# A decoder layer on one core: the first group's preparation in another order, with fewer transfers

**Profile.** The page is one execution under the profiler, slowest core; times in us unless marked ns, Lnnn a source line. Parts: engine busy times, 40 slices in busy tenths (PEclk is TensorE's granted clock), DMA queues, the critical chain, the costliest instruction groups (busy, mean ns, idle before and its releaser), DMA issues.

```text
span 3014.7 us, 68202 instructions
## 1 busy us (share of the span) xinstructions
PE 2856.2 (95%) x28800; PEld 2563.7 (85%) x28800; DVE 1836.1 (61%) x3289; ACT 1504.3 (50%) x3202; POOL 1488.5 (49%) x1261
## 2 busy tenths in 40 slices
PE   3899999999999999999999989999999999999997
PEld 3888888788788888888888879999999999999986
DVE  4565566566566666666666665655555556555566
ACT  4455455555555556665555544543334444333344
POOL 5567666666666666666666662121213312121124
PEclk8999999999999999999999999999999999999999
DMA  4223133132232423122222222111112111111001
GB/s 153 62 80 91 56 86 85 56 92 69 74 101 82 135 78 84 54 80 77 83 62 73 72 87 62 33 46 33 46 32 57 53 32 42 37 46 32 29 18 56
DMA packets 108874, 197.98 MB, mean 66 GB/s; under 512 B 25112, under 2 KB 35608, under 8 KB 108568
## 3 DMA queue, kind: packets, MB, share of 16 engines
q1 hardware_dynamic: 88856, 154.81, 18.2%
q10 hardware_dynamic: 17664, 34.61, 3.5%
q0 software_dynamic: 2048, 4.20, 0.5%
HBM read 176.78 MB, written 16.78 MB: 64 GB/s over the span
## 4 chain that ended last, share of the span: by engine, by line
PE 57%; DVE 25%; ACT 7%; issue 7%; POOL 2%; DMA 1%; ACTq 1%; SPq 1%; DVEq 0%; POOLq 0%
PE big L1689 24%; PE bank L1689 13%; PE bank L1781 12%; DVE nmx L1303 7%; DVE P L1309 5%; PE big L1781 4%; DVE xacc L1331 3%; DVE rall L1325 3%; DVE qTl L1298 2%; ACT qTh L844 2%; PE big L1761 2%; ACT P L889 2%; ACT pth L898 1%; ACT oTh L904 1%; ACTq L909 1%
## 5 line engine op out<-in xcount | busy, mean ns | idle before, releaser
L726 POOL TENSOR_TENSOR ptl<-P,pth 128x576 fp32r<-128x576 f32 x512 | 724.5, 1434 | 228.3 <-ACT pth L898 227.6
L889 ACT ACTIVATE P<-big,nmx 128x576 f32<-128x576 f32 x512 | 379.2, 741 | 322.5 <-DVE nmx L1303 319.9
L1781 PE MATMUL bank<-pth,vh 32*128 32x256 f32 x2304 | 382.4, 299 | 61.0 <-issue 30.8
L1309 DVE STREAM_TRANSPOSE P<-P 128x576 f32<-128x576 f32 x512 | 386.4, 764 | 72.1 <-ACT P L889 71.2
L1781 PE MATMUL bank<-pth,vl 32*128 32x256 f32 x2304 | 378.3, 295 | 5.6 <-issue 5.6
L1781 PE MATMUL bank<-ptl,vh 32*128 32x256 f32 x2304 | 375.9, 294 | 4.0 <-issue 4.0
L1303 DVE TENSOR_REDUCE nmx<-big 128x1 f32<-128x576 f32 x512 | 376.7, 746 | 3.2 <-PE big L1761 1.7
L898 ACT ACTIVATE pth<-P 128x576 fp32r<-128x576 f32 x512 | 347.3, 681 | 48.2 <-DVE P L1309 46.7
L1781 PE MATMUL big<-pth,vh 32*128 32x256 f32 x2304 | 360.8, 301 | 5.7 <-issue 5.2
L1781 PE MATMUL big<-pth,vl 32*128 32x256 f32 x2304 | 354.4, 294 | 5.4 <-issue 5.4
L1781 PE MATMUL big<-ptl,vh 32*128 32x256 f32 x2304 | 352.8, 294 | 2.5 <-issue 2.4
(11 more groups left out here) (282 smaller groups left out, 9168.8 us busy)
## 6 DMA issues: line engine op xcount, KB each, us to landing
rall<-kept_r ACTq DMA_DIRECT2D x64, 512.0 KB
raw<-in_wo SPq DMA_DIRECT2D x64, 256.0 KB, 2.8
raw<-in_wq SPq DMA_DIRECT2D x62, 256.0 KB, 2.8
raw<-in_xWq SPq DMA_DIRECT2D x33, 256.0 KB, 2.8
raw<-in_xWo SPq DMA_DIRECT2D x32, 256.0 KB, 2.7
rawb<-in_xWo SPq DMA_DIRECT2D x32, 256.0 KB, 2.7
rawb<-in_xWq SPq DMA_DIRECT2D x31, 256.0 KB, 2.8
vh<-kept_vh SPq DMA_DIRECT2D x28, 224.0 KB, 4.0
```

Source lines behind the costliest of these rows:

```text
L726: pool.tensor_tensor(third_columns(ptl, i), blocks_of(i), f(third_columns(pth, i)), ALU.subtract).then_inc(p_low(i), 1)
L889: act.activation(P[:, i % PSLOTS, :].rearrange("p (k n) -> p k n", k=2), ps_s[i % 2][:, :, 0:HALF], ACT.Exp, bias=nmx[:, i % 8:i % 8 + 1], ...
L1309: dve.transpose(P[:, i % PSLOTS, :], P[:, i % PSLOTS, :]).then_inc(p_turned(i), 1)
L1781: m = pe.matmul(ps_o[a][:, 0:256], v[r, s, :], p[r, lo:hi + 1:hi - lo, b, :, :], start=first, stop=final)
```

**Timings so far.**

| | before |
|---|---|
| median of 3 runs (lowest, highest) | 3016.63 us (3015.26, 3017.02) |
| time of the profiled execution | 3016.53 us |
| its span in the profile | 3014.7 us |
| TensorE matmuls busy | 2856.2 us, 95% |
| VectorE, ScalarE, GpSimd busy | 1836.1 us (61%), 1504.3 us (50%), 1488.5 us (49%) |
| mean granted TensorE clock | 0.978 of full speed |
| TensorE busy from 0 to 40 us | 0.00, 3.19, 8.50, 6.30 us in each 10 us |
| TensorE busy from 40 to 80 us | 7.98, 2.00, 0.00, 1.67 us in each 10 us |
| granted clock from 40 to 80 us | 0.83, 0.75, 0.50, 0.50 |

**Computes.**

```python
q = (x @ wq.T).reshape(b, l, NH, HD)            # 32 sequences of 64 tokens, 32 heads of 128
k = (x @ wk.T).reshape(b, l, NKV, HD)           # 8 key-value heads
v = (x @ wv.T).reshape(b, l, NKV, HD)
q = apply_rope(q, freqs_cos, freqs_sin)
k = apply_rope(k, freqs_cos, freqs_sin)
k_sel = k_cache[block_idx].reshape(-1, NKV, HD)
v_sel = v_cache[block_idx].reshape(-1, NKV, HD)
k_full = jnp.concatenate([k_sel, k[0]], axis=0)  # 512 + 64 = 576 keys, for all sequences
v_full = jnp.concatenate([v_sel, v[0]], axis=0)
...
scores = jnp.einsum('bhld,bhtd->bhlt', qh, k_full) / math.sqrt(HD)
out = jnp.einsum('bhlt,bhtd->bhld', jax.nn.softmax(scores, axis=-1), v_full)
...
x = _layernorm(x + _L0_attn_ref(x, ...))
x = _layernorm(x + _L0_xattn_ref(x, ctx_4096, ...))
x = _layernorm(x + _L0_ffn_ref(x, ...))
```

**Modification.** The constants of the rotation come from the host as one array and by one load, and the block indices as one laid-out array by one load. The low halves of the first eight tiles of x are all VectorE's. The new values of group 0 are computed one step earlier (`task(-2)`), and ScalarE and GpSimd split the gathered values of group 0 earlier in their order. The sync engine stores the gathered values of group 0 and loads them back before it loads further weights and `xacc`; the new values follow, and the keys are kept last. The stores and loads of values take one transfer where they took two or four, with another order of blocks in `kept_v`, for which `block_of` picks the matching block of the probabilities. The declarations of the one new signal, `out_n`, are left out below.

```diff
 
+def block_of(b):
+
+    return 4 * (b % 4) + b // 4 if b < 16 else b
+
+
 def out_bank(k, t):
...
     if k == -2:
+        return [("vn", 0)]
+    if k == -1:
         return []
-    if k == -1:
-        return [("vn", 0)]
     g, c = divmod(k, 4)
...
 
-def decoder_kernel(nc, xt, x, ctxt, fcos, fsin, wq_v, wk_v, wv_v, wo_v, k_cache, v_cache, block_idx,
+def decoder_kernel(nc, xt, x, ctxt, rope, wq_v, wk_v, wv_v, wo_v, k_cache, v_cache, block_idx,
                    wq2_v, bqk_in, wkv2_v, wo2_v, xbo, fw_v, fb, fa_v, fB, fp, out):
...
             rall = sb("rall", [128, 8, 128], F32, one)
-            cosb = sb("cosb", [128, 64], F32, one)
-            sinb = sb("sinb", [128, 64], F32, one)
-            ccol = sb("ccol", [128, 2], F32, one)
+            turns = sb("turns", [128, 130], F32, one)
+            cosb, sinb, ccol = turns[:, 0:64], turns[:, 64:128], turns[:, 128:130]
             cs2 = sb("cs2", [128, 1], F32, one)
...
         def low_on_dve(kind, n):
-            return (kind == "wo2" and n % 2 == 1) or (kind == "x" and n % 2 == 0) or (kind, n) == ("wq", 0)
+            return (kind == "wo2" and n % 2 == 1) or (kind == "x" and (n < HT or n % 2 == 0)) or (kind, n) == ("wq", 0)
...
                     for dst, src in ((vh, kept_v[0]), (vl, kept_v[1])):
-                        for a in range(4):
-                            sp.dma_start(f(dst[32 * a:32 * a + 32, s:s + m, :]),
-                                         src[n % G][:, b:b + m, :]).then_inc(sem(event), 16)
+                        sp.dma_start(f(dst[:, s:s + m, :]), src[n % G][:, b:b + m, :].unsqueeze(0).to_broadcast(
+                            [4, 32, m, 128])).then_inc(sem(event), 16)
                     b += m
...
                 gate.wait_ge(s_done, 32 * (n - 1))
+                gate.wait_ge(out_kv, n % G)
                 for dst, src in ((kTh, kept_k[0]), (kTl, kept_k[1])):
...
                 for dst, src in ((kept_v[0], krot), (kept_v[1], rkv)):
-                    for a in range(4):
-                        sp.dma_start(dst[g][:, a:16:4, :], src[32 * a:32 * a + 32, :, :]).then_inc(out_v(("v", g)), 16)
-
-            def keep_new(g):
+                    sp.dma_start(dst[g][:, 0:16, :].rearrange("i (a j) d -> a i (j d)", a=4),
+                                 src[:, :, :].rearrange("p j d -> p (j d)")).then_inc(out_v(("v", g)), 16)
+
+            def keep_new_values(g):
+                gate.wait_ge(tile_lo, ("vn", g))
+                for dst, src in ((kept_v[0], vnh), (kept_v[1], vnl)):
+                    sp.dma_start(dst[g][:, 16:18, :].rearrange("i a d -> a i d"), f(src[:, :])).then_inc(out_n(g), 16)
+                gate.wait_ge(out_v, ("v", g))
+                gate.wait_ge(out_n, g)
+
+            def keep_keys(g):
                 gate.wait_ge(tile_lo, ("kT", g))
...
                 for dst, src in ((kept_k[0], kTh), (kept_k[1], kTl)):
-                    sp.dma_start(dst[g], f(src[:, g % 2, :])).then_inc(out_kv(("k", g)), 16)
-                gate.wait_ge(tile_lo, ("vn", g))
-                for dst, src in ((kept_v[0], vnh), (kept_v[1], vnl)):
-                    for a in range(2):
-                        sp.dma_start(dst[g][:, 16 + a, :], f(src[32 * a:32 * a + 32, :])).then_inc(out_kv(g), 16)
-                gate.wait_ge(out_v, ("v", g))
-                gate.wait_ge(out_kv, g)
-
-            for a in range(4):
-                sp.dma_start(bidx[32 * a:32 * a + 32, :], bi[a:a + 1, :].to_broadcast([32, 4]),
-                             allow_slow_non_contiguous=True).then_inc(in_idx("blocks"), 16)
+                    sp.dma_start(dst[g], f(src[:, g % 2, :])).then_inc(out_kv(g), 16)
+
+            sp.dma_start(bidx[:, :], block_idx).then_inc(in_idx("blocks"), 16)
             for a in FIRST[:5]:
                 load(*a)
-            sp.dma_start(cosb[:, :], fcos.to_broadcast([128, 64])).then_inc(in_cst("cos"), 16)
-            sp.dma_start(sinb[:, :], fsin.to_broadcast([128, 64])).then_inc(in_cst("sin"), 16)
-            for i, v in enumerate((fcos, fsin)):
-                sp.dma_start(
-                    ccol[:, i:i + 1], v.rearrange("a (d o) -> (a d) o", o=1).unsqueeze(1).to_broadcast([64, 2, 1]),
-                    allow_slow_non_contiguous=True).then_inc(in_cst("all"), 16)
+            sp.dma_start(turns[:, :], rope).then_inc(in_cst("all"), 16)
             for a in FIRST[5:10]:
                 load(*a)
+            for i in (10, 11):
+                wait_split(gate, *FIRST[i - 10])
+                load(*FIRST[i])
             at = 0
...
                 at += 1
-            for i in (10, 11):
-                wait_split(gate, *FIRST[i - 10])
-                load(*FIRST[i])
             sp.dma_start(bqk[:, :], bqk_in).then_inc(in_bqk("bqk"), 16)
...
                 end_of_next = first_of_next + (sum(len(a) for a in PLAN[k + 1]) if k + 1 in PLAN else 0)
-                while at < min(end_of_next, first_of_next + 3):
+                fresh = g + 1 if c == 2 and 0 <= g < G - 1 else None
+                if k == -1:
+                    keep_values(0)
+                    gate.wait_ge(out_v, ("v", 0))
+                    load_values(0, 0, 16, in_va, 0)
+                while at < min(end_of_next, first_of_next + (2 if k == -1 else 3)):
                     load_one(at)
                     at += 1
-                fresh = 0 if k == -1 else g + 1 if c == 2 and 0 <= g < G - 1 else None
-                if fresh is not None:
-                    keep_values(fresh)
                 if k == -1:
+                    keep_new_values(0)
+                    load_values(0, 16, 18, in_vb, 0)
                     for a in FIRST:
...
                         load_x(p, 0)
+                    keep_keys(0)
+                if fresh is not None:
+                    keep_values(fresh)
                 while at < end_of_next:
...
                 if fresh is not None:
-                    keep_new(fresh)
-                if k == -1:
-                    early_values(0)
-                    late_values(0)
-                elif c == 2 and g < 15:
+                    keep_new_values(fresh)
+                if c == 2 and 0 <= g < 15:
                     early_values(g + 1)
+                if fresh is not None:
+                    keep_keys(fresh)
                 if c == 3 and G - 2 <= g < 14:
...
                     gather_v(g + 1)
+                if k == -1 or (0 <= g < G - 1 and c == 2):
+                    values_low(g + 1)
                 for a in early:
                     weight_low(*a)
-                if k == -1 or (0 <= g < G - 1 and c == 2):
-                    values_low(g + 1)
                 if real(k + 1):
...
                 if g >= 1:
-                    gate.wait_ge(out_kv, g - 1)
+                    gate.wait_ge(out_n, g - 1)
                 act.activation(vnh[:, :], ps_o[2][0:64, 0:128], ACT.Copy).then_inc(tile_hi(("vn", g)), 1)
...
                     split_high(act, gate, *a)
-                if k == -1 or (0 <= g < G - 1 and c == 2):
+                if 0 <= g < G - 1 and c == 2:
                     values_hi(g + 1)
...
                     turned_hi(8 * (k + 2) + 1)
+                if k == -2:
+                    values_hi(0)
                 if after:
...
                 gate.wait_ge(in_cst, "all")
-                dve.tensor_scalar(cosb[:, :], cosb[:, :], SCALE, None, ALU.mult).then_inc(prep("cos"), 1)
-                dve.tensor_scalar(sinb[:, :], sinb[:, :], SCALE, None, ALU.mult).then_inc(prep("sin"), 1)
-                dve.tensor_tensor(ccol[:, :], ccol[:, :], ccol[:, :], ALU.mult).then_inc(prep("squares"), 1)
+                dve.tensor_scalar(cosb, cosb, SCALE, None, ALU.mult).then_inc(prep("cos"), 1)
+                dve.tensor_scalar(sinb, sinb, SCALE, None, ALU.mult).then_inc(prep("sin"), 1)
+                dve.tensor_tensor(ccol, ccol, ccol, ALU.mult).then_inc(prep("squares"), 1)
                 gate.wait_ge(prep, "squares")
...
                 dst = krot[:, :, :].rearrange("p b (d o) -> p b d o", o=2)
-                cb = cosb[:, :].unsqueeze(1).to_broadcast([128, 4, 64])
-                sn = sinb[:, :].unsqueeze(1).to_broadcast([128, 4, 64])
+                cb = cosb.unsqueeze(1).to_broadcast([128, 4, 64])
+                sn = sinb.unsqueeze(1).to_broadcast([128, 4, 64])
                 for o in range(2):
...
                             first, final = b == 0 and j == 0, b == KB - 1 and j == 2
-                            m = pe.matmul(ps_o[a][:, 0:256], v[r, s, :], p[r, lo:hi + 1:hi - lo, b, :, :], start=first,
+                            m = pe.matmul(ps_o[a][:, 0:256], v[r, s, :], p[r, lo:hi + 1:hi - lo, block_of(b), :, :], start=first,
                                           stop=final)
...
     fa = a['L0_ffn_A'].transpose(1, 0, 2).reshape(4, 128, 128).transpose(1, 0, 2).reshape(128, 512)
-    laid = [('xt', _blocks(x)), ('x', a['x']), ('ctxt', _blocks(c)), ('cos', a['L0_attn_freqs_cos']),
```

(14 more changed lines are left out.)

**After the run.** The kernel now needs 4.2% more time.

| | before | changed |
|---|---|---|
| median (lowest, highest), 8 runs each | 3016.15 us (3013.87, 3019.69) | 3143.32 us (3137.52, 3151.34) |
| ratio, with its 95% interval | | 1.0422 (1.0408 to 1.0435): slower |
| span of the profiled execution | 3014.7 us | 3145.7 us |
| TensorE matmuls busy | 2856.2 us, 95% | 2861.1 us, 91% |
| mean granted TensorE clock | 0.978 | 0.958 |

A forecast was written before the change was run, and what follows sets the result against it. The prediction held the kernel bound, where the change acts, by values in flight before the first values product. It summed 3016.6 - 28 (that product sooner) + 2 (GpSimd's hidden work returning) to about 2990 us, range 2983 to 3000.

The forecast's parts named there:

- That values in flight bound the start, and that the old order of stores, x and keys held them up: Before the first values product at 78.33 us: TensorE idles 25.34 us for data, with stores and reloads issued late.
- some 2 us are given back later: Beside the first group's output: work GpSimd hid in the wait now stands there, returning about 2 us.
- That reloads would take as long as before, in fewer transfers: First group: stores at about 38 us, reload until 47; later groups: one short wait lost or gained, nothing counted.
- That the new values would be back by 49 us: First group: new values, brought a quarter-group forward and stored ahead of x and keys, are back by 49 us.
- The forecast first product at 49 to 51 us: TensorE's first product of probabilities and values comes at 49 to 51 us, 28 us sooner than 78.33.
- the forecast gain of 26 us: Whole kernel: 28 us sooner at the first values product, less about 2 us returned, from 3016.6 to about 2990 us.
- The other side: At 15 later reloads: one broadcast load slower than four, 4 us each, 60 against 26, thus 3050 us; slower 0.03.

**Why the prediction was wrong.**

The forecast was 2990 us, 26 us less than the kernel before; the changed kernel took 3143.32 us, 127 us more.

**The main cause.** The change loads each head's values back by one transfer whose source is a broadcast of 4 by 32 rows. Such a transfer moves at the rate of 4 of the 16 DMA engines. In the changed kernel the DMA share (the mean busy share of the 16) is 0.25 to 0.26 with 104 to 106 GB/s from 675 to 681 us, where TensorE comes to wait for such a load, and TensorE waits 141.8 us in 15 places where it had waited 3.5 us in one. With only this load put into four transfers of 32 rows again, the changed kernel takes 3005.92 us instead of 3143.32; with only this load added, the kernel before takes 3160.88 us instead of 3012.32.

**Why 4 engines.** The broadcast of 2 by 32 rows ran at a share of 0.12 to 0.13 and 52 to 54 GB/s, half of that of 4 by 32, and took 3479.86 us: 337 us more. At 105 GB/s the 2.36 MB of a reload (18 blocks of 64 KB, high and low) take 22.5 us and at 53 GB/s 44.5, by which 15 reloads should lose 330 us; TensorE's waits for values grew by 306.0 us, from 141.8 to 447.8, and the first values product came 23.2 us later. The same load as one transfer from four copies in DRAM, 128 rows outermost, brought the time to 2999.08 us. Nor does it take a broadcast: the changed kernel's stores of the cache values are none, have an outermost dimension of 4, and show 0.25 to 0.26 from 40 to 44 us. So it is the outermost dimension, not size, count, order or the broadcast as such. The Trainium skill, "DMA: Bandwidth & Descriptors", section "Why a DMA increments its semaphore by 16 and not by 1", states this rule: the engines used are the largest number up to 16 that divides the slowest dimension (other than 1) of both sides. The traces agree, with shares of 0.25 to 0.26, 0.12 to 0.13, 0.97 to 1.05 and 0.91 to 1.03 for outermost dimensions of 4, 2, 32 and 128.

**Step by step.**
- *That values in flight bound the start, and that the old order of stores, x and keys held them up:* right as far as the runs show. With values stored and loaded ahead of x, in parts, the kernel took 3002.95 us beside 3015.14, and the first values product came at 66.33 us instead of 78.33. That this gain comes from the order, and not from the shorter load of constants or the low halves taken from GpSimd, was only argued: no run separates them, but in that kernel the values' low halves were done no sooner (40.09 us for 39.81), while their stores were issued at 40.18 instead of 46.96. Whether some 2 us are given back later, as forecast for work that GpSimd had hidden in the wait, stays open. By the medians all 12 us arrive at the end, by the two profiled executions 8.1, and the runs of this variant spread over 10 us.
- *That reloads would take as long as before, in fewer transfers:* the step that failed. The sum took the merged transfers as free: it let the first reload end about 9 us after the stores and counted nothing for the later ones, whose waits grew by 138.3 us. In the changed kernel the two stores were issued at 36.38 us and the reload that waits for them only at 45.09, since their outermost dimension is 4 as well (DMA share 0.25 to 0.26 from 40 to 44 us). That reload came 7.5 us after the issue of the stores had ended; with four transfers each it came 1.3 us after. The second part of the reload, forecast back by 49 us, was issued by 81.97: it waited for the new values' stores, which stood behind 2 MB of narrow loads. With only the loads in four transfers, it was issued by 66.12 us.
- *That the new values would be back by 49 us:* wrong even without the narrow transfers. With all values moved in parts, the new values' stores were issued by 52.21 us but landed 7.7 us later, behind 2 MB of reloads that had been put ahead of them, and only then could their own reload start. In the kernel before they took 8.9 us behind 2 MB of x (issued by 55.29, reload from 64.21): the new order put one load of 2 MB in the place of another. The forecast first product at 49 to 51 us came at 66.33. So the forecast gain of 26 us was mis-sized: without the merged transfers the rest of the change gives 12.
- *The other side, that one broadcast transfer delivers more slowly than four did, at 4 us for each of 15 reloads, 3050 us:* the right outcome, without the reason, sized at 4 us where 138.3 us over 15 waits make 9.2 us each, and all slower outcomes together were given 3 chances in 100. No row spoke for or against it; what could be read was the shape in the diff, a leading 4 in place of 32 rows.

**Where 131 us of span lie.** 9.0 us at the first values product, 138.3 us in later waits for values, less 16.8 us of small waits that these presumably swallow. The clock adds next to nothing. After TensorE had stood idle since about 678 us, the granted clock was 0.50 of full speed from 683 to 687 us (1.2 GHz, the lower of its two levels), yet from the first values product on TensorE's busy time is 2829.0 us, where it was 2828.3. The other 4 us or so by which busy time rose lie ahead of that product.

**What to carry to other kernels.**

Before merging transfers, read the outermost dimension of both sides: a leading 4 or 2, a broadcast above all, takes 4 or 2 of 16 DMA engines, which can cost far more than the issues saved; here four transfers of 32 rows beat one by about 137 us. In a profile, a DMA share that stands flat at 0.25 or 0.12 while an engine waits for a transfer is a sign of it. And when transfers are reordered so that one chain starts sooner, price what the small last link of that chain now queues behind: here 64 KB took 7.7 us behind 2 MB, in place of 8.9.

**What the runs showed of the hardware.**

- **Wide transfers behind a narrow one came late.** In the changed kernel ScalarE waited 173.1 us in 16 places for weights that come in by ordinary transfers issued after the values, 9.7 us in 2 places with the loads in four. The sum of TensorE's waits closes without them, so they seem to add little of their own. In transfers from 90 to 1700 us, the median landing of the same 256 KB of a key weight rose from 3.7 us in the kernel before to 17.1. Waits of the changed kernel:

```profile
ACT woTh L482 <- DMA raw<-in_wo: 173.1, 16, 27.1
```

- **Even the issue of a transfer was held.** In the changed kernel one store of new values kept the sync engine's queue for 19.74 us (issued at 48.40), where the median of its eight is 488 ns. It was issued while 2 MB ran on 4 engines, and its outermost dimension is 2. With the broadcasts of 2 by 32 rows the issue of an ordinary weight load took 9.67 us. That a full queue of those engines held them is only argued; no run isolates it.
- **The rate of one engine.** 104 to 106 GB/s on 4 and 52 to 54 GB/s on 2 make 26 to 27 GB/s for each, and the sixteen together moved 426 GB/s in the best window of 2 us.
- **A full share is not yet the full rate.** With values loaded by transfers of 32 rows the share stood at 0.97 to 1.05 from 50 to 58 us, but only 209 to 268 GB/s were moved; from four copies, at 0.91 to 1.03 from 49 to 57 us, it was 314 to 426 GB/s. Why stays open.
